# Two local attention layers: one block of plain fp32 matmuls in each step, score pairs that share banks

### What does this kernel compute?

```python
h = shift_token(x)
q, k, v = jnp.split(h @ wqkv, 3, axis=-1)          # 8 heads of 64
q, k = l2norm(q) * qs, l2norm(k) * ksc
q, k = rotary_xpos(q, k)
# windows of 128 tokens; each looks at itself and at the window before
sim = jnp.einsum('bhwid,bhwjd->bhwij', 8 * bq, bk) # 128 x 256 for a head
attn = softmax(where(mask, -big, sim))
o = jnp.einsum('bhwij,bhwjd->bhwid', attn, bv)
x = x + o @ wo
...
# then a gated MLP
```

### Which lines change?

Each step on TensorE now does the values projection, then `weighted` for all four pairs of the window before, then `scores` for all four pairs, then the three other projections, then all the transposes of probabilities. Pairs 0 and 1 share two banks for their scores, pairs 2 and 3 the other two; each turned pair has a bank of its own. The last step of a layer is followed by four pairs of `weighted` instead of two. ScalarE and VectorE take the input of t+2 ahead of the outputs of t-1, and VectorE's third maximum comes ahead of the first scaling. The norms of keys and queries get one clamp and one power together instead of two each, and the sum of the rotated parts is written in place.

```diff
@@ -1047,6 +1047,14 @@
 
         return i + (j + n) // 2, (j + n) % 2
 
+    def score_half(p, h2):
+
+        return ps_s[p // 2][:, h2, p % 2 * 2 * P:(p % 2 + 1) * 2 * P]
+
+    def turned_bank(p):
+
+        return ps_s[p // 2][:, p % 2, :]
+
     with nc.Block() as block:
 
         @block.gpsimd
@@ -1060,28 +1068,21 @@
             pool.affine_select(out=before_mask[:], in_=before_mask[:], compare_op=ALU.is_ge, fill=NEG, base=0,
                                pattern=[[1, P]], channel_multiplier=-1).then_inc(const_made, 1)
 
-            def norm_inverse(l, i, j, s):
-                n = 2 * (WINDOWS * l + 2 * i + j) + 1 - s
-                pool.wait_ge(norm_ready, n + 1)
-                pool.tensor_tensor(side(rnorm, s), side(norm2, s), side(minus_half, s), ALU.pow).then_inc(r_ready, 1)
-
-            def unit_vectors(l, i, j, s):
-
-                n = 2 * (WINDOWS * l + 2 * i + j) + 1 - s
-                pool.wait_ge(crossed_ready, n + 1)
-                if not is_first(i, j):
-                    pool.wait_ge(k_turned if s else q_turned, WINDOWS * l + 2 * i + j)
-                pool.tensor_tensor(side(unit, s), straight[:, s], crossed[:, s], ALU.add).then_inc(added, 1)
-                pool.wait_ge(r_ready, n + 1)
-                pool.wait_ge(added, n + 1)
-                pool.tensor_tensor(side(unit, s), side(unit, s), side(rnorm, s).unsqueeze(2).broadcast_to([P, HL, DL]),
-                                   ALU.mult).then_inc(u_ready, 1)
-
             def window(l, i, j):
-                norm_inverse(l, i, j, 1)
-                unit_vectors(l, i, j, 1)
-                norm_inverse(l, i, j, 0)
-                unit_vectors(l, i, j, 0)
+
+                t = WINDOWS * l + 2 * i + j
+                for s in (1, 0):
+                    pool.wait_ge(crossed_ready, 2 * t + 2 - s)
+                    pool.tensor_tensor(straight[:, s], straight[:, s], crossed[:, s], ALU.add).then_inc(added, 1)
+                pool.wait_ge(norm_ready, t + 1)
+                pool.tensor_tensor(rnorm, norm2, minus_half[:], ALU.pow).then_inc(r_ready, 1)
+                pool.wait_ge(added, 2 * t + 2)
+                pool.wait_ge(r_ready, t + 1)
+                for s in (1, 0):
+                    if not is_first(i, j):
+                        pool.wait_ge(k_turned if s else q_turned, t)
+                    pool.tensor_tensor(side(unit, s), straight[:, s], side(rnorm, s).unsqueeze(2).broadcast_to([P, HL, DL]),
+                                       ALU.mult).then_inc(u_ready, 1)
 
             def inverse_deviation(l, i, j):
                 t = CHUNKS * l + 2 * i + j
@@ -1252,8 +1253,8 @@
 
                 t = WINDOWS * l + 2 * i + j
                 pe.wait_ge(u_ready, 2 * t + 2 - s)
-                if s == 1 and not is_first(i, j):
-                    pe.wait_ge(pt_kept, PAIRS * t - 1)
+                if not is_first(i, j):
+                    pe.wait_ge(pt_kept, PAIRS * (t - 1) + 2 - s)
                 for p in range(PAIRS):
                     rows = side(unit, s)[:, 2 * p:2 * p + 2, :].rearrange("p h d -> p (h d)")
                     mm = pe.transpose(ps_s[0][:, 1 - s, p * P:(p + 1) * P], rows, ident[:])
@@ -1265,33 +1266,28 @@
                 products(pe, ps_k[:], lambda part, f: ht[j][:, part, f, :],
                          lambda part, f: wqkv_s[:, part, f, 2 * INNER:3 * INNER], KE).then_inc(v_made, 1)
 
-            def scores(l, i, j, first):
-
-                t = WINDOWS * l + 2 * i + j
-                if first == 0:
-                    pe.wait_ge(k_kept, t + 1)
-                    pe.wait_ge(q_kept, t + 1)
-                    if not is_first(i, j):
-                        pe.wait_ge(pt_kept, PAIRS * t)
-                for p in (first, first + 1):
-                    if first:
-                        pe.wait_ge(max_ready, PAIRS * t + p - 1)
+            def scores(l, i, j):
+
+                t = WINDOWS * l + 2 * i + j
+                pe.wait_ge(k_kept, t + 1)
+                pe.wait_ge(q_kept, t + 1)
+                if not is_first(i, j):
+                    pe.wait_ge(pt_kept, PAIRS * t)
+                for p in range(PAIRS):
                     for h2 in range(2):
                         r = slice(h2 * DL, (h2 + 1) * DL)
-                        mm = pe.matmul(ps_s[p % 2][:, h2, 0:2 * P], queries[r, p, :], keys[r, p].rearrange("d s n -> d (s n)"),
+                        mm = pe.matmul(score_half(p, h2), queries[r, p, :], keys[r, p].rearrange("d s n -> d (s n)"),
                                        start=True, stop=True)
-                    mm.then_inc(s_made, 1)
+                    if p % 2:
+                        mm.then_inc(s_made, 1)
 
             def turn_prob(l, i, j, p):
                 t = WINDOWS * l + 2 * i + j
                 pe.wait_ge(p_ready, PAIRS * t + p + 1)
-                if p < 2:
-                    pe.wait_ge(max_ready, PAIRS * t + p + 3)
-                else:
-                    pe.wait_ge(pt_kept, PAIRS * t + p - 1)
+                pe.wait_ge(max_ready, PAIRS * t + 2 * (p // 2) + 2)
                 for h2 in range(2):
                     for s in range(2):
-                        mm = pe.transpose(ps_s[p % 2][:, 0, (2 * h2 + s) * P:(2 * h2 + s + 1) * P],
+                        mm = pe.transpose(turned_bank(p)[:, (2 * h2 + s) * P:(2 * h2 + s + 1) * P],
                                           prob[p][:, h2, s * P:(s + 1) * P], ident[:])
                 mm.then_inc(pt_made, 1)
 
@@ -1320,24 +1316,19 @@
             def step(l, i, j, before=True, next2=True, next3=True):
                 turn_side(l, i, j, 1)
                 turn_side(l, i, j, 0)
+                project_v(l, i, j)
                 if before:
-                    weighted(l, *away(i, j, -1), 2)
-                    weighted(l, *away(i, j, -1), 3)
-                project_v(l, i, j)
-                scores(l, i, j, 0)
+                    for p in range(PAIRS):
+                        weighted(l, *away(i, j, -1), p)
+                scores(l, i, j)
                 if next2:
                     project_side(l, *away(i, j, 2), 1)
-                scores(l, i, j, 2)
                 if before:
                     project_out(l, *away(i, j, -1))
-                turn_prob(l, i, j, 0)
-                turn_prob(l, i, j, 1)
                 if next2:
                     project_side(l, *away(i, j, 2), 0)
-                turn_prob(l, i, j, 2)
-                turn_prob(l, i, j, 3)
-                weighted(l, i, j, 0)
-                weighted(l, i, j, 1)
+                for p in range(PAIRS):
+                    turn_prob(l, i, j, p)
                 if next3:
                     turn_h(l, *away(i, j, 3))
 
@@ -1404,7 +1395,7 @@
                 step(l, WI - 2, 1, next3=False)
                 step(l, WI - 1, 0, next2=False, next3=False)
                 step(l, WI - 1, 1, next2=False, next3=False)
-                for p in (2, 3):
+                for p in range(PAIRS):
                     weighted(l, WI - 1, 1, p)
                 project_out(l, WI - 1, 1)
                 pe.wait_ge(weights_split, 4 * l + 4)
@@ -1466,7 +1457,7 @@
                 act.wait_ge(pt_made, PAIRS * t + p + 1)
                 if not is_first(i, j):
                     act.wait_ge(pv_done, PAIRS * (t - 1) + p + 1)
-                act.activation(prob_t[p].rearrange("p h s n -> p (h s n)"), ps_s[p % 2][:, 0, :], ACT.Copy).then_inc(pt_kept, 1)
+                act.activation(prob_t[p].rearrange("p h s n -> p (h s n)"), turned_bank(p), ACT.Copy).then_inc(pt_kept, 1)
 
             def outputs_hi(l, i, j):
                 t = WINDOWS * l + 2 * i + j
@@ -1478,10 +1469,10 @@
             def step(l, i, j, before=True, next2=True):
                 keep_keys(l, i, j)
                 keep_queries(l, i, j)
+                if next2:
+                    project(l, *away(i, j, 2))
                 if before:
                     outputs_hi(l, *away(i, j, -1))
-                if next2:
-                    project(l, *away(i, j, 2))
                 keep_values(l, i, j)
                 exponentials(l, i, j, 0)
                 exponentials(l, i, j, 1)
@@ -1579,13 +1570,14 @@
 
             def norms(l, i, j, s):
 
-                n = 2 * (WINDOWS * l + 2 * i + j) + 1 - s
-                dve.wait_ge(sq_ready, n + 1)
+                t = WINDOWS * l + 2 * i + j
+                dve.wait_ge(sq_ready, 2 * t + 2 - s)
                 if not is_first(i, j):
-                    dve.wait_ge(r_ready, n - 1)
+                    dve.wait_ge(r_ready, t)
                 dve.tensor_reduce(side(norm2, s), side(square, s), AX.X, ALU.add).then_inc(norm_sum, 1)
-                dve.wait_ge(norm_sum, n + 1)
-                dve.tensor_scalar(side(norm2, s), side(norm2, s), 1e-24, None, ALU.max).then_inc(norm_ready, 1)
+                if s == 0:
+                    dve.wait_ge(norm_sum, 2 * t + 2)
+                    dve.tensor_scalar(norm2, norm2, 1e-24, None, ALU.max).then_inc(norm_ready, 1)
 
```

(14 more changed lines are left out.)

### What did one profiled run look like?

How to read it: one execution, slowest core, us unless ns; L and a number is a source line. 1 busy time by engine, 2 the same in 40 slices (tenths; PEclk the granted TensorE clock), 3 DMA queues, 4 the chain that set the end, 5 groups by cost and what they waited for, 6 DMA issues and landing times. The chain is left out here.

```text
span 2082.6 us, 44863 instructions
## 1 busy us (share of the span) xinstructions
PE 1849.6 (89%) x14144; PEld 1352.4 (65%) x14144; DVE 1485.2 (71%) x4558; ACT 1199.6 (58%) x2749; POOL 885.3 (43%) x926
## 2 busy tenths in 40 slices
PE   6659999999957999999977999599999999699976
PEld 5544444444425777777766888477777777488875
DVE  5356899999927888888864444488888888444423
ACT  3214788888864777777763333277777777433321
POOL 1001333333324566555634444355566555244433
PEclk9775999999988999999998999799999999899998
DMA  4742223323212101111003220201101110122128
GB/s 163 239 179 60 52 64 73 73 73 73 59 61 66 29 27 32 32 30 30 24 22 121 61 61 31 78 27 31 30 27 32 32 31 22 56 61 61 51 81 262
DMA packets 129388, 136.32 MB, mean 65 GB/s; under 512 B 13844, under 2 KB 112936, under 8 KB 129080
## 3 DMA queue, kind: packets, MB, share of 16 engines
q1 hardware_dynamic: 129208, 134.11, 21.8%
HBM read 87.32 MB, written 46.68 MB: 64 GB/s over the span
## 5 line engine op out<-in xcount | busy, mean ns | idle before, releaser
L1066 POOL TENSOR_TENSOR plain<-plain,l_minus_half 128x8 f32<-128x8 f32 x128 | 210.8, 1647 | 378.8 <-DVE plain L1588 378.8
L815 ACT ACTIVATE prob<-ps_t 128x512 f32<-128x512 f32 x576 | 313.2, 598 | 82.3 <-PE ps_t L739 77.5
L1459 ACT ACTIVATE plain<-plain 128x256 f32<-128x256 f32 x512 | 255.4, 500 | 84.1 <-DVE plain L1617 84.1
L876 DVE CUSTOM_DVE_ANT_0 ps_s<-ps_s,causal 128x512 f32<-128x512 f32 (+3 forms) x512 | 235.2, 521 | 18.6 <-PE ps_s L700 12.3
L597 POOL TENSOR_SCALAR_AFFINE_SELECT prob<-prob 128x256 f32<-128x256 f32 x256 | 99.5, 407 | 312.2 <-ACT prob L815 312.0
L405 PE MATMUL l_ps_k<-wqkv_s,rounded 128*128 128x512 f32 x768 | 215.4, 416 | 14.1 <-DVE rounded L1577 11.2
L765 PE MATMUL ps_o<-prob,vs 128*32 128x256 f32 (+1 forms) x2816 | 195.1, 368 | 7.1 <-ACT sums L822 4.9
L882 DVE TENSOR_REDUCE minus_far<-ps_s 128x1 f32<-128x512 f32 x256 | 164.4, 685 | 32.6 <-PE ps_s L700 29.7
L405 PEld LDWEIGHTS l_ps_k<-wqkv_s,rounded 128*128 128x128 f32 x768 | 137.2, 192 | 71.9 <-DVE rounded L1577 30.1
L739 PE MATMUL ps_t<-qs,ks 50*128 50x512 f32 (+3 forms) x768 | 151.4, 433 | 18.8 <-ACT max_parts L831 16.9
L1627 DVE TENSOR_SCALAR plain<-plain 128x256 f32<-128x256 f32 x512 | 161.2, 357 | 9.1
(11 more groups left out here) (145 smaller groups left out, 3701.1 us busy)
## 6 DMA issues: line engine op xcount, KB each, us to landing
q_parts<-shared SPq DMA_DIRECT2D x32, 256.0 KB
k_parts<-shared SPq DMA_DIRECT2D x32, 256.0 KB
qs<-q_parts SPq DMA_DIRECT2D x64, 128.0 KB, 2.8
ks<-k_parts SPq DMA_DIRECT2D x64, 128.0 KB, 3.0
plain<-layer_in SPq DMA_DIRECT2D x128, 64.0 KB, 1.9
plain<-layer_in SPq DMA_DIRECT2D x64, 128.0 KB, 2.2
layer_mid<-plain SPq DMA_DIRECT2D x64, 128.0 KB, 1.7
plain<-layer_mid SPq DMA_DIRECT2D x32, 256.0 KB, 4.9
```

Source lines behind the costliest of these rows:

```text
L815: act.activation(buffer_of(j, n)[:, h], ps_t[:, bank_of("tile", n, h)], ACT.Exp).then_inc(p_ready, 1)
L876: ins = dve.tensor_tensor_reduce(made, made, causal[:, CHUNK - n:CHUNK], -1.0, -NEG, ALU.add, ALU.min, minus_max[half][:, h, t:t + 1])
L1066: pool.tensor_tensor(side(rnorm, s), side(norm2, s), side(minus_half, s), ALU.pow).then_inc(r_ready, 1)
L1459: ins = act.activation(prob[p][:, h2, :], prob[p][:, h2, :], ACT.Exp, bias=minus_max[:, h:h + 1], scale=-1.0, accum_out=row_sum[:, h:h + 1])
```

### How fast was the old version?

| | |
|---|---|
| median of three runs | 2083.54 us |
| the profiled execution, its time | 2084.32 us |
| its span | 2082.6 us |
| TensorE matmul busy | 1849.6 us (89%) |
| VectorE, ScalarE, GpSimd busy | 1485.2, 1199.6, 885.3 us |
| granted TensorE clock from 950 to 990 us | 1.00 |

### What did the forecast say?

A loop through the softmax, not TensorE alone (13.05 us), was to bound a local step at 13.2 us: 0.45 us saved 64 times, 29 us, less 2 for tails, gives 2056 us, 8 times in 10 within 2028 to 2086.

### What happened to the run time?

Run time went down by 1.4%.

| | us |
|---|---|
| before, median | 2082.97 (2070.95 to 2091.32, 4 runs) |
| after, median | 2048.25 (2042.13 to 2058.8, 4 runs) |
| after over before | 0.9861, 95% interval 0.9813 to 0.9909 |
| the profiled execution after, its span | 2051.4 (2082.6 before) |
| a step of the local layers | 13.27 (13.65 before) |

The kernel became 1.4% faster. From the first to the last transpose of keys, the two layers' attention took 424.8 and 423.8 us before and 410.7 and 411.6 us after: 26.3 us of the 31.2 us by which the two profiled spans differ lie where the change acts. The rest lies outside and is within the spread of the runs.

A forecast was written before the change was run, and what follows sets the result against it.

The forecast's parts named there:

- TensorE sets the pace before: Local layers' steps of 13.65 us: TensorE, busy 39.85 of 40 us, sets the pace; VectorE is next with 35.45.
- Six borders fewer, 0.1 us each: TensorE, local layers: six of eight borders between plain fp32 blocks and other work go, saving 0.6 us a step, to 13.05.
- A second loop of 13.1 to 13.2 us ends last: Local step: last pair's transposes, projections, weighted pairs, output split, then maxima to scalings take 13.1 to 13.2 us, outlasting TensorE.
- The norm part is off the path: VectorE's saved clamp (0.6 us) and GpSimd's single longer power, with over 5 us of slack, do not affect the step.
- The way to the other side: Loop through outputs, maxima and last pair runs 0.8 us later than summed: step 14.0 us, kernel 2106 us; slower given 0.14.
- Tails: Ends of the two local layers: longer after the change, costing 2 us of the saving in all.

### Why was the prediction right, and where it wasn't?

The time was right: 2056 us forecast, 2048.25 measured, 0.38 us a step saved where 0.45 was forecast. It was so partly by luck, as two errors nearly cancelled (below). Main cause of the measured gain: the new order takes five of eight changes of tile shape between matmuls (borders) out of each step of the local layers, which saves TensorE 0.96 us a step (with the new order and banks and the old norm part the kernel took 2027.28 us, ratio 0.9772; the new banks alone, in the old order, shortened no block on TensorE). The joint norms, one clamp and one power for keys and queries together, give 0.58 us of it back, because GpSimd's multiplies of unit vectors then fall onto VectorE's first scaling of probabilities (with the second multiply made to start behind that scaling and nothing else changed, the kernel took 2008.48 us, ratio 0.9682).

- **TensorE sets the pace before.** Held: it was busy for 39.85 of 40 us. But the loop through the softmax stood close behind: the joint norms alone, in the old order, made TensorE wait 0.51 us a step and the kernel 1.5% slower.
- **Six borders fewer, 0.1 us each, so that TensorE by itself would need 13.05 us a step.** Direction right, count and size wrong. The border between weighted values (128x64) and scores (64x128) remains, as both are fp32 but of different tile shape, so five went away. The cost was taken from how much longer a projection beside scores was, which misses the blocks of weighted values and transposes. Measured it is 0.17 to 0.19 us: the blocks that had the five borders became 0.96 us shorter, and splitting the weighted pairs around the values projection added two borders and 0.34 us to the blocks concerned. TensorE alone needs 12.60 us a step, 1.05 less than before; 0.10 of this is no border but the turning of the probabilities, 1.97 us before and 1.87 where the scaling isn't held up. What makes a border is the shape: between fp32 transposes and fp32r projections, both 128x128, the loader was not idle for a border in either kernel. The Trainium skill, page "TensorEngine Tiling (Array Packing)", section "Key Properties", states that a change of tiling mode drains TensorE; the idle loader at each such change, 0.17 to 0.36 us, agrees.
- **A second loop of 13.1 to 13.2 us ends last.** The loop runs from a window's last scaling over TensorE's transposes, values and weighted pairs and the split of the outputs to the next window's maxima and scalings. It does end last (13.27 us, TensorE waits for the scalings), but not for the reasons summed. Its terms were 6.5 us up to the maxima and 6.4 to 6.6 from the first maximum to the last scaling, which is 12.9 to 13.1 and not 13.1 to 13.2. The first part took 6.39 us. The second took 6.88 us (935.89 to 942.77), but 6.21 in the kernel whose second multiply waits for the scaling, so 0.67 us of it is the collision with GpSimd. Without that the loop needs no more than 12.60 us. The sum was 0.5 to 0.6 us too high and the collision of 0.67 us was unseen; that the two nearly cancelled is luck.
- **The norm part is off the path.** This is the step that failed. The power was put down as harmless because the unit vectors are needed over 5 us later, and that slack exists; what matters is when GpSimd's instructions run. The power of 128x16 takes 2.91 us, against 1.65 for each 128x8, and both multiplies come after it, 1.2 us after the first maximum begins. The saved clamp (a total of 75.7 us fell to 48.4) was more than paid for by the scalings (161.2 us rose to 206.8). That the two instructions collide is shown by the runs; that it is over access to SBUF is inferred from which instructions grew. The Trainium skill, page "GPSIMD Engine Reference", section "Specifications", says that GpSimd's SBUF interfaces are shared with VectorE and in contention with its two-port modes. The trace agrees: a scaling from SBUF to SBUF went from 350 to 1146 ns beside a multiply, while a maximum that reads PSUM stayed at 0.42 us. In which mode the scaling ran no row shows.
- **The way to the other side**, that hand-overs and the order of the exponentials make the loop 0.8 us later than summed, 14.0 us a step, did not come about. The collision made the first scaling 0.79 us longer, a cause that was not among those named, and it met a loop that was shorter than summed. In the old order with the new banks alone the same collision led to 14.52 us a step and 2130.2 us.
- **Tails** were put at 2 us for both layers together; no run measured them by themselves.

### What carries over to other kernels?

Sort TensorE's work by tile shape, not only by data type: each change cost 0.17 to 0.19 us here, and five of them in a step of 13.65 us were 7%. When VectorE scales or clamps in SBUF on the path that ends last, look at what GpSimd does in SBUF at that very time, and not only at how much slack its results have: a wait that moved one of its instructions by less than a microsecond was worth about 2% of this kernel. And where a change has parts, run them apart: here one part gave 0.96 us a step, another cost 0.58, and two parts put alone into the old order made it slower.

### What did the runs show of the hardware that was not expected?

- A VectorE instruction of 350 ns can take 1146 ns when it comes up just after GpSimd has begun one of 1.04 us; the small clamp of the norms (128x8), 171 ns by itself, took 1025 ns in the kernel before, beside an addition on GpSimd (the two rows below). Where the scaling was first, GpSimd's multiply grew instead, from 1.04 to 1.19 us. GpSimd's spans are rough, so which engine had the access at a given moment is inferred.

```profile
964.30 1.28 POOL L1074 TENSOR_TENSOR plain<-plain 128x512 f32<-128x512 f32 x1
964.58 1.02 DVE L1588 TENSOR_SCALAR plain<-plain 128x8 f32<-128x8 f32 x1
```

- GpSimd's power grows with its length: 1.65 us for 128x8, 2.91 us for 128x16; a multiplication of 128x16 took 0.223 us.
- The collision came and went with the phase: with the same norm part (two clamps, two powers) the steps met it in the old order with the new banks (14.52 us a step) and with the values projection moved (13.62 us); the kernel before (13.65 us) and the new order (12.69 us) missed it in all but two steps each.
